# 32-byte list entries, another order of the work ahead of an expert loop, and unread products in PE's rests

## The edit

- `ENTRY = 8`: an entry of the lists has 8 words of 4 bytes instead of 2. The list's store of zeros at the start and its load grow from 128 to 512 KB. `pair` is set to zero first. `listed` now lies in GT's memory.
- PE: `down(B - 1, 2)` stands between `turn_rows(0)` and `turn_rows(1)` instead of ahead of both. The wait for all of `base` stands in step 1 instead of ahead of step 0.
- DVE: `base(f - 1, 3)` goes ahead of `read_weights`; two `split_half` and `base(B - 1, 2)` move behind the loop's first row splits. ACT: `split_piece(9)` moves there too.
- `keep_clock(n, dst)`: n products of ident with itself, which nothing reads, at the start and in the first batch. PE's first wait asks for one more constant, `pair`'s zeros.

```diff
...
 LIST = TOK
 TILES = 2 * TOK // P + E - 1
 LISTS = E * LIST
+ENTRY = 8
 BLOCKS = LIST // P
 ROWS = TOK + TILES * P
 RING = 3
...
 
         xrows = nc.dram_tensor("xrows", (TOK + 1, D), F32)
         image = nc.dram_tensor("image", (5 * P, HALF), F16)
-        lists = nc.dram_tensor("lists", (LISTS, 2), I32)
+        lists = nc.dram_tensor("lists", (LISTS, ENTRY), I32)
 
 
 
...
         send = rows[:, 0:3 * PER * P].bitcast(F16).rearrange("p (v g r) -> p v g r", v=3, g=2 * PER)
         in_row = rows[:, 3 * PER * P:4 * PER * P].bitcast(F16).rearrange("p (g r) -> p g r", g=2 * PER)
         in_block = rows[:, 4 * PER * P:5 * PER * P].bitcast(F16).rearrange("p (g r) -> p g r", g=2 * PER)
-        listed = sb("listed", [P, P, 2], I32)
+        listed = GT[:, :, :, :, :].rearrange("p s h c t -> p (s h c t)").bitcast(I32)[:, 0:P * ENTRY].rearrange(
+            "p (r c) -> p r c", r=P)
         got0 = sb("got0", [P, 3, P], F16)
         got = sb("got", [P, 3, P], F16)
         spot_i = sb("spot_i", [P, 2, 2 * PER], I32)
...
         seen = sb("seen", [P, E])
         slot = sb("slot", [P, 2, 2, PER], I32)
         last_slot = sb("last_slot", [P, 2, PER], I32)
-        pair = sb("pair", [P, 2, PER, 2, 2], I32)
+        pair = sb("pair", [P, 2, PER, 2, ENTRY], I32)
         tile_no = sb("tile_no", [P, TILES])
         tab = sb("tab", [P, 2, TILES], I32)
 
...
         FIRST_ROUNDS = -(-E // RING)
         ROUTE2 = 7
         PLACED = (ROUTE2 - 1, ROUTE2)
-        CONSTS = 23
+        CONSTS = 24
         HOTS = 3 * PER
 
         def turn_halves(make, kind, i, src):
...
             sp.wait_ge(zeroed, 1)
             sp.dma_start(xrows[TOK:TOK + 1, :], Y[0:1, 0, :]).then_inc(st_init, 16)
             sp.dma_start(lists[:, :].rearrange("(p f) c -> p (f c)", p=P),
-                         Y[:, 0, 0:LISTS // P * 2].bitcast(I32)).then_inc(st_init, 16)
+                         rows[:, 0:LISTS // P * ENTRY].bitcast(I32)).then_inc(st_init, 16)
 
             def store_base(b, i0=0, i1=PER):
                 for i in range(i0, i1):
...
             pool.memset(before_e[:, :], 1.0).then_inc(consts, 1)
             pool.memset(upto_e[:, :], 1.0).then_inc(consts, 1)
             pool.memset(not_last[:, :], 1.0).then_inc(consts, 1)
-            pool.wait_ge(consts, 6)
+            pool.memset(pair[:, :, :, :, :].bitcast(F32), 0.0).then_inc(consts, 1)
+            pool.wait_ge(consts, 7)
             pool.affine_select(out=ident[:, :], in_=ident[:, :], compare_op=ALU.not_equal, fill=1.0,
                                base=0, pattern=[[-1, P]], channel_multiplier=1).then_inc(consts, 1)
             pool.affine_select(out=earlier[:, :], in_=earlier[:, :], compare_op=ALU.is_gt, fill=0.0,
...
             pool.iota(tile_no[:, :], pattern=[[1, TILES]], base=0, channel_multiplier=0,
                       allow_small_or_imprecise_dtypes=True).then_inc(consts, 1)
             pool.memset(minus_half[:, :], -0.5).then_inc(consts, 1)
-            pool.memset(Y[:, 0, :], 0.0).then_inc(zeroed, 1)
+            pool.memset(rows[:, 0:LISTS // P * ENTRY], 0.0).then_inc(zeroed, 1)
 
             def power(w, var, done, n):
 
...
                 got0_high()
                 for i in range(PER):
                     turn_hi(c, "g", i)
-                split_piece(9)
 
             def probabilities_hi(b, i):
                 turn_hi(b, "p", 2 * i)
...
             act.wait_ge(st_img, 16 * len(IMAGE))
             rows_hi(0, 0)
             rows_hi(1, 1)
+            split_piece(9)
             tanh_e(0, 0)
             for it in range(FIRST_ROUNDS):
                 for s in range(RING):
...
                 base(f - 1, 2)
                 hidden(f, 2)
                 turn_lo(c, "g", 1)
+                base(f - 1, 3)
                 read_weights()
-                split_half(2 * LO_FIRST - 2)
-                split_half(2 * LO_FIRST - 1)
-                base(f - 1, 3)
                 turn_lo(c, "g", 2)
                 hidden(f, 3)
                 base(f, 0)
                 turn_lo(c, "g", 3)
                 base(f, 1)
-                base(f, 2)
 
             def shared_lo_half(h):
                 at = E * WE + h * (HALF // 2)
...
                         split_half(2 * LO_FIRST + 3 * j + n)
 
             rows_lo(0, 0)
+            base(B - 1, 2)
             rows_lo(1, 1)
+            split_half(2 * LO_FIRST - 2)
+            split_half(2 * LO_FIRST - 1)
             hidden_e(0, 0)
             base(B - 1, 3)
             for it in range(FIRST_ROUNDS):
...
                 turn_g(f, 2)
                 down(f, 1)
                 turn_g(f, 3)
-                down(f, 2)
 
             def iteration(b, prev):
                 if prev is None:
...
                     if i < 2:
                         scores(b + 1, i + 1)
                     if i == 2:
+                        if prev is None:
+                            keep_clock(8, turn_bank[0])
                         turn_x2(b, 0)
 
-            pe.wait_ge(consts, 8)
+            def keep_clock(n, dst):
+
+                for _ in range(n):
+                    nc.tensor.matmul(dst[:, 0:P], ident[:, :], ident[:, :], start=True, stop=True)
+
+            pe.wait_ge(consts, 9)
+            keep_clock(14, mm_bank[3])
+            pe.wait_ge(ln1_power, 1)
+            keep_clock(2, mm_bank[3])
             for i in range(PER):
                 turn_x(None, i)
+                if i > 0:
+                    keep_clock(2, mm_bank[3])
             pe.wait_ge(wq_lo, 1)
+            keep_clock(4, mm_bank[3])
             split_done(None, "x", 3)
             project(0, 0)
             project(0, 1)
...
             pe.wait_ge(k_lo, NG)
             turn_x(0, 0)
             turn_x(0, 1)
+            pe.wait_ge(q_lo, 1)
+            keep_clock(5, mm_bank[0])
             pe.wait_ge(q_lo, 4)
             pe.wait_ge(k_filled, GH)
             scores(0, 0)
             turn_x(0, 2)
             turn_x(0, 3)
             scores(0, 1)
+            keep_clock(4, mm_bank[0])
             scores(0, 2)
+            keep_clock(4, mm_bank[0])
             iteration(0, None)
             pe.wait_ge(gate_lo, 1)
             pe.wait_ge(shared_lo, 2)
...
                     hidden_e(j + 1, (s + 1) % RING, e_next)
                 e = expert_of(j)
                 pe.wait_ge(egT_lo, j + 1)
+                if isinstance(j, int) and j == 1:
+                    pe.wait_ge(base_ready, NT)
                 if not isinstance(it, int) or it > 0:
                     pe.wait_ge(ey_ready, j - 2)
                 if isinstance(j, int) and j == TILES - 1:
...
             pe.wait_ge(table_ready, 2)
             e = expert_of(0)
             turn_rows(0, 0, 0)
+            down(B - 1, 2)
             turn_rows(1, 1, 0)
             hidden_e(0, 0, e)
             down(B - 1, 3)
-            pe.wait_ge(base_ready, NT)
             for it in range(FIRST_ROUNDS):
                 for s in range(RING):
                     step(it, s)
```

## The program it belongs to

```python
def attention(q, latent_kv, Wq, Wkv_expand, Wout):      # 16 heads of 32, 64 context rows
    qp = q @ Wq.T
    k, v = jnp.split(latent_kv @ Wkv_expand.T, 2, axis=-1)
    scores = jnp.einsum('bhqd,bhkd->bhqk', qh, kh) * inv_sqrt_d
    scores = jnp.where(causal, scores, jnp.finfo(scores.dtype).min)
    out = jnp.einsum('bhqk,bhkd->bhqd', jax.nn.softmax(scores, axis=-1), vh)
    return out.transpose(0, 2, 1, 3).reshape(b, sq, H) @ Wout.T

def ffn(x, gate_w, w1, w2, w3, ws1, ws2, ws3):          # 8 experts of 256, 2 of them for a token
    weights, idx = jax.lax.top_k(softmax(xf @ gate_w.T), 2)
    h = jnp.einsum('td,eid->eti', xf, w1)
    g = silu(h) * jnp.einsum('td,eid->eti', xf, w3)
    eo = jnp.einsum('eti,edi->etd', g, w2)
    y = jnp.einsum('etd,te->td', eo, comb)               # comb: the weights of the chosen experts
    z = silu(xf @ ws1.T) * (xf @ ws3.T) @ ws2.T          # the shared expert
    return y + z

x = x + jnp.tanh(g_xattn[0]) * attention(layernorm(x), ctx_512, Wq, Wkv_expand, Wout)
x = x + jnp.tanh(g_ffn[0]) * ffn(layernorm(x), gate_w, w1, w2, w3, ws1, ws2, ws3)
```

## The kernel as it stood

| | |
|---|---|
| median of 3 runs | 464.02 us (462.73 to 467.85) |
| profiled execution, its time / its span | 461.79 us / 460.1 us |
| busy share of the span, PE / DVE / ACT / POOL | 88% / 67% / 52% / 50% |
| 9.6 to 31.7 us: PE busy, DVE busy, granted clock | 17.98 us, 18.54 us, 0.92 |
| 31.7 to 240 us: granted clock | 1.00 |
| 240 to 265 us: PE busy, DVE busy, granted clock | 17.89 us, 18.80 us, 0.88 |
| 265 to 275 us: PE busy, granted clock | 7.11 us, 0.97 |
| 275 to 330 us: PE busy, granted clock | 55.00 of 55 us, 1.00 |
| start of a step of the loop, from one to the next | 4.54 us |
| first xn1 tile ready, first transpose on PE | 9.5 us, 9.61 us |
| list's load (`listed<-lists`, 128 KB), issue to landing | 2.1 us |
| first reading of the list by DVE | 254.55 us |
| last indirect DMA into the lists issued | 241.86 us |
| first gather of rows issued, first transpose of them | 257.15 us, 265.84 us |
| waits of ACT for its first tanh and DVE for its first `hidden_e` | 1.99 us, 1.68 us |

### Profiler output for the unedited kernel

The page is one execution under the profiler, slowest core; times in us unless marked ns, Lnnn a source line. Parts: engine busy times, 40 slices in busy tenths (PEclk is TensorE's granted clock), DMA queues, the critical chain, the costliest instruction groups (busy, mean ns, idle before and its releaser), DMA issues.

```text
span 460.1 us, 8279 instructions
## 1 busy us (share of the span) xinstructions
PE 404.6 (88%) x2739; PEld 219.4 (48%) x2740; DVE 306.7 (67%) x663; ACT 239.8 (52%) x432; POOL 229.0 (50%) x205
## 2 busy tenths in 40 slices
PE   1887887999999999898978679999999999999980
PEld 1454543555446554464443235555555555555540
DVE  4879998888688875898865849954444444444430
ACT  2697785676637866756223326834344343434330
POOL 4018435636266662589250315474655555555422
PEclk9899999999999999999998899999999999999997
DMA  8930001606006085076175678666666666566543
GB/s 304 420 112 2 0 6 65 229 2 228 3 0 229 2 297 139 32 268 187 66 110 105 210 229 254 130 106 125 105 108 125 125 103 125 99 129 116 92 66 46
DMA packets 20768, 58.64 MB, mean 127 GB/s; under 512 B 3521, under 2 KB 3777, under 8 KB 20354
## 3 DMA queue, kind: packets, MB, share of 16 engines
q1 hardware_dynamic: 11234, 37.77, 25.5%
q0 software_dynamic: 9504, 20.48, 24.6%
HBM read 35.54 MB, written 22.70 MB: 127 GB/s over the span
## 4 chain that ended last, share of the span: by engine, by line
PE 59%; DVE 19%; ACT 7%; POOL 6%; issue 5%; DMA 1%; POOLq 0%; another core or an unknown queue 0%; DVEq 0%; ACTq 0%
PE bank L1668 44%; PE bank L1673 10%; DVE arena L1059 4%; ACT arena L702 3%; PE bank L1810 2%; POOL GT L612 2%; DVE mv L1095 2%; POOL arena L587 2%; DVE mx L1180 1%; ACT arena L750 1%; POOL ln L554 1%; PE bank L1798 1%; DVE xn L1149 1%; DVE x_sb L1279 1%; PE bank L1821 1%
## 5 line engine op out<-in xcount | busy, mean ns | idle before, releaser
L1668 PE MATMUL bank<-arena,GT 128*128 x468 | 107.4, 379 | 0.0
L686 POOL DMA_INDIRECT out<-rows,entry x39 | 61.9, 1588 | 69.9 <-issue 34.8
L1668 PE MATMUL bank<-arena,gT 128*128 (+1 forms) x336 | 81.7, 380 | 4.8 <-DVE x_sb L1279 3.8
L1668 PEld LDWEIGHTS bank<-arena,GT 128*128 128x128 f16 x468 | 45.8, 98 | 46.5
L702 ACT ACTIVATE arena<-bank 128x512 f16<-128x512 f32 (+1 forms) x88 | 48.7, 587 | 26.2 <-PE bank L1668 13.1
L663 POOL DMA_INDIRECT rows<-xrows,entry x39 | 39.6, 1016 | 38.1 <-DVE entry L1459 14.3
L1058 DVE TENSOR_TENSOR gT<-bank,gT 128x256 f16<-128x256 f32 x55 | 23.1, 420 | 44.7 <-ACT gT L702 42.2
L1668 PEld LDWEIGHTS bank<-arena,gT 128*128 128x128 f16 x336 | 32.9, 99 | 41.7 <-issue 6.7
L1059 DVE SCALAR_TENSOR_TENSOR arena<-bank,arena 128x512 f16<-128x512 f32 (+1 forms) x72 | 44.6, 664 | 12.0 <-ACT arena L702 9.3
L1668 PE MATMUL bank<-arena,x2T 128*128 128x512 f16 x192 | 45.7, 390 | 2.1 <-DVE gg L1272 1.7
L1668 PE MATMUL bank<-arena 128*128 128x512 f16 x192 | 45.3, 390 | 2.2 <-DVE arena L1058 2.2
(11 more groups left out here) (174 smaller groups left out, 645.4 us busy)
## 6 DMA issues: line engine op xcount, KB each, us to landing
x_sb<-in_experts SPq DMA_DIRECT2D x9, 768.0 KB
rows<-in_experts SPq DMA_DIRECT2D x6, 768.0 KB, 6.2
xrows<-xn SPq DMA_DIRECT2D x16, 256.0 KB
out<-x_sb SPq DMA_DIRECT2D x16, 256.0 KB
image<-GT SPq DMA_DIRECT2D x5, 768.0 KB, 4.2
arena<-image SPq DMA_DIRECT2D x10, 384.0 KB, 5.7
x_sb<-in_x SPq DMA_DIRECT2D x1, 2048.0 KB, 15.4
x_sb<-in_x SPq DMA_DIRECT2D x2, 512.0 KB, 4.0
```

The costliest lines, as they stand in the source:

```text
L686: nc.gpsimd.indirect_dma_start(out=out, out_offset=bass.IndirectOffsetOnAxis(ap=entry[:, 1, j:j + 1], axis=0), in_=Y[:, j % RING, :], in_o ...
L1668: last = nc.tensor.matmul(dst, a, b, start=n == 0, stop=n == len(steps) - 1)
```

## Measured

Faster: a run takes 3.2% less time than it did.

| | before | after |
|---|---|---|
| median | 464.84 us (462.73 to 467.85, 4 runs) | 449.83 us (448.87 to 452.13, 4 runs) |
| ratio after / before, 95% interval | | 0.968, 0.9611 to 0.9748 |
| profiled execution: time / span | 461.79 / 460.1 us | 452.13 / 450.4 us |
| its mean granted clock | 0.982 | 0.986 |

The kernel became 15.0 us faster; 6.1 us were predicted. The two profiled executions lie only 9.7 us apart: that of before is faster than any timed run of these four, that of after is its slowest. So the two traces show two thirds of the difference; the rest lies in what differs from one execution to the next.

A forecast was written before the change was run, and what follows sets the result against it. PE was taken as paced by short waits on DVE, ACT and DMA up to the expert loop, then busy almost without a gap. Start 1.4 plus order 4.7 gave 6.1 us of 464.0: 457.9 us, range 454.5 to 461.5.

The forecast's parts named there:

- something that DVE takes back: At the start, DVE, busy 18.5 of 22.1 us, takes back part of the about 1.7 us gained; 1.4 us counted.
- this zero: First batch's attention: the later unread products sit in rests after which the clock was 1.00 anyway; gain 0.
- The start: First two projections: products keeping PE busy from about 2.4 us bring the clock up before the first transposes; 1.4 us.
- The order ahead of the loop: Before the expert loop: earlier update, kept clock and filled rests give 6.6 us, less 1.9 us for risks; 4.7 us.
- The feared new wait for the first gather: Ahead of the loop: gather may not have landed when PE comes at about 261 us; part of 1.9 us off.
- the moved splits: Ahead of the loop: they just fill DVE's and ACT's waits of 1.7 and 2.0 us; part of 1.9 us off.
- The longer entries: List's load, 128 to 512 KB: four times 2.1 us from about 245 us lands before its reader at 254.55 us; costs 0.
- The feared way to the slower side: List's load lands at about 262 us, 7 us late, clock lost again: 469.7 us; slower by over 1% 0.04.

## Looking back

### Why the prediction was too cautious: the clock of other executions

The kernel took 449.8 us; 457.9 us (454.5 to 461.5) were predicted. The direction was right, the size was not.

**The main cause of the gain: unread products that keep TensorE's clock up.** With these products alone the kernel took 456.3 against 464.1 us, ratio 0.9871, 6.0 us by the ratio (2.6 to 9.4 us). That is the largest of the three parts, though the intervals overlap (new order of the work ahead of the loop alone 4.3 us, longer list entries alone 1.8 us). The mean granted clock rose from 0.9731 to 0.9842 with them, worth at most 5.2 of the 6.0 us. The prediction gave them 1.4 us: 1.7 us for the first two projections, less something that DVE takes back, and nothing for those in the first batch's attention.

**The step that failed is this zero.** It was read from the one trace of before, whose granted clock was 1.00 from 31.7 to 240 us. But the clock is lost there in other executions. After the same rest of 3.1 us at 75 us the twelve products that follow took 2.75 us in that trace, 5.24 us in the kernel with the new order alone, which is the same up to there, and 5.17 us in the one with longer entries alone. In a third trace the granted clock was 0.76 from 30 to 44 us instead, against 1.00 before. With the later unread products alone the kernel took 458.5 against 464.7 us, ratio 0.9874, about 5.9 us (3.1 to 8.6), where the prediction had nothing; the mean clock accounts for at most 3.8 us of it.

Whether a rest of 2 to 3 us costs the clock differs from one execution of this kernel to the next, and the profiled execution was lucky: its mean clock was 0.982, that of 25 runs of the same kernel 0.9731. Over 460 us that is 0.9% or 4.1 us; the one of after was below its own mean (0.986 against 0.9895, 1.6 us). Together this is the size of the 5.3 us by which the timed difference (15.0 us) exceeds that of the two traces (9.7 us). It is an upper bound for the clock, for something else varies too: runs of before with the same mean clock of 0.973 took 460.0, 462.9 and 464.2 us. The Trainium skill, "TensorE: Matmul & The Clock Gate", section "What's actually happening", says that the window over which the clock gate watches activity runs freely and isn't reset when a kernel starts, and that the point at which the clock changes varies for this reason. These traces fit that, with a granted clock of 0.51 from 76 to 82 us in one and 1.00 in another after the same work; they don't show the window itself.

**The start.** That the first projections would run at full clock was right: 5.35 instead of 7.03 us for 24 products. The gain at the first scores was 1.9 us between the two traces, against 1.4 predicted. In time this term was too small as well: with the unread products ahead of the first projection alone the kernel took 458.7 against 464.7 us, ratio 0.9866, about 6.2 us (3.4 to 9.1), of which the mean clock accounts for at most 2.8 us.

**The order ahead of the loop** was sized rightly: 4.7 us predicted, 5.8 us between the two traces, and with the order alone 4.3 us by the timed ratio (0.9908) and 4.8 us in its trace. In the trace of after the rests of 2.45, 1.59 and 1.31 us went, and the clock did not fall there; with the order alone it fell once there (0.86 from 260 to 270 us). The feared new wait for the first gather was 0.39 us at most, 4.3 us after its issue; 1.9 us were taken off for it and for the moved splits and not all of that was due.

**The longer entries** were priced at nothing, for their larger load alone. The load does no harm (3.7 instead of 2.1 us), but the reading behind this was wrong. It let the load start at about 245 us and take four times as long. In the trace of before the load is issued at 249.06 us, and 8.4 us from there would have ended at 257.5 us, behind its reader at 254.55 us. That the zero held for the load was luck: it took less than half of the 8.4 us. And the prediction left out the other side, the writing. With two words in entries side by side the DMA engines were busy 6.2 to 7.6 us for each megabyte moved beside the scatters, with entries 32 bytes apart 3.0 to 3.2 us. The list's load, which waits for the last scatter to land, was issued 5.9 to 6.9 us after that scatter's issue had ended instead of 1.1 to 1.7 us.

In time this is the smallest part: with longer entries alone 460.5 against 464.1 us, ratio 0.9961 (0.9923 to 1.0), some 1.8 us, and not clear of zero. The two traces of before and after differ by 2.1 us at this place: before, ACT and DVE were held up until 247.4 us, and PE rested 1.71 us. That the close entries bring this about is not shown: two of five traces with them have such a standstill, three have none, as have the three traces with entries 32 bytes apart. A kernel that writes only 8 bytes at the wider spacing was as fast (0.9957) as the one that writes 32, with the same DMA rows, so the spacing counts and not the size. The Trainium skill, "DMA: Bandwidth & Descriptors", section "Specifications", says that below 512 bytes a DMA engine reads, modifies and writes. Both kinds of write are below that, and no run here shows the step itself; the rows show a difference of spacing, at 8 bytes in both cases.

**The feared way to the slower side** was that the list's load would land 7 us late, behind its reader. It did not come: the load, issued at 243.2 us, landed 3.7 us later, before its reader at 249.05 us.

**What stays open.** The three parts alone give 12.1 us by their ratios, all together 14.9 us, with an interval of 11.7 to 18.1 us that holds both. By the mean clock of all runs the clock accounts for at most 7.7 of the 15.0 us. The unread products ahead of the first projection and those of the first batch bring about 6 us each when alone and 6.0 us together; the clock explains at most 2.8 and 3.8 us of it. One candidate for the rest is the standstill of ACT and DVE at 243 to 249 us. It cost some 3 us in the trace of before, and none of the three traces with unread products and entries side by side has it; whether these products prevent it or those executions merely missed it is not known. That code fetches behind the held-up transfers stopped the two engines was argued, not shown.

### What to carry to other kernels

Before a clock loss is priced at zero because the trace shows 1.00, compare the profiled execution's mean clock and time with those of the other runs. Where it stands at the lucky end, each rest of PE like those here (2 to 3 us) may be a loss in other executions, and products that nothing reads, placed in waits that PE has anyway, are worth trying. The same care holds for a difference between two traces: run a part alone before the gap is credited to it. Where many DMA descriptors write small list entries at once, try them 32 bytes apart, even where they hold 8 bytes: here it halved the time that the DMA engines needed for the transfers beside them, though little of it reached the kernel's time. Moving the operation that PE waits for ahead of work with slack on the same engine brought about what its rests and the clock behind them cost, and that could be read from one trace.

### What was not expected of the hardware

- 8-byte scatters into entries side by side slow other queues' transfers: 576 packets of 1.57 MB took 56.8% of the 16 engines for 20 us, against 37.8% for 792 packets and 2.56 MB with the same bytes written 32 bytes apart.
- A rest of 3.1 us on PE was followed by full clock in one execution (2.75 us for twelve products) and by the lower level in others (5.17 and 5.24 us).
- ACT and DVE stood still for some 1.7 us and more with their inputs ready while such scatters were landing, in two of five traces.
